# An attention and gated-recurrence kernel on one core: the centred key projection is formed from a mean of the keys, slab 0 is loaded by halves on two queues, and the orders are redone

**Profile.** The page is one execution under the profiler, slowest core; times in us unless marked ns, Lnnn a source line. Parts: engine busy times, 40 slices in busy tenths (PEclk is TensorE's granted clock), DMA queues, the critical chain, the costliest instruction groups (busy, mean ns, idle before and its releaser), DMA issues.

```text
span 103.6 us, 1890 instructions
## 1 busy us (share of the span) xinstructions
PE 97.7 (94%) x620; PEld 86.4 (83%) x620; DVE 74.6 (72%) x194; ACT 49.8 (48%) x107; POOL 33.6 (32%) x60
## 2 busy tenths in 40 slices
PE   6999999989999999999999999999999999999930
PEld 6999896979997789887888888999988888899920
DVE  0455598999999989996841899999923014798980
ACT  0516997336288970177316932643204163721630
POOL 5005329539881069670600007005000040000540
PEclk9999999999999999999999999999999999999997
DMA  2999999900000000000000000000200002400066
GB/s 33 276 366 427 403 399 387 331 32 0 9 0 3 0 0 0 0 0 6 0 0 0 0 0 0 3 0 6 101 0 0 0 0 82 171 6 28 23 206 199
DMA packets 5465, 9.06 MB, mean 87 GB/s; under 512 B 464, under 2 KB 3408, under 8 KB 5456
## 3 DMA queue, kind: packets, MB, share of 16 engines
q1 hardware_dynamic: 4448, 6.77, 18.3%
q10 hardware_dynamic: 1008, 2.18, 5.9%
HBM read 6.85 MB, written 2.10 MB: 86 GB/s over the span
## 4 chain that ended last, share of the span: by engine, by line
PE 71%; DMA 10%; DVE 9%; SPq 2%; POOL 2%; issue 1%; ACT 1%; DVEq 0%; POOLq 0%; ACTq 0%
PE p_ring L1068 33%; PE p_ring L1120 11%; DMA XX<-xx 10%; PE p_ring L1147 9%; PE p_ring L1129 5%; PE p_slab L1046 4%; PE p_scores L993 2%; PE p_slab L1035 1%; PE p_slab L1036 1%; DVE X L782 1%; DVE st L679 1%; PE p_slab L1171 1%; PE p_scores L1171 1%; DVE st L617 1%; PE p_probsT L1011 1%
## 5 line engine op out<-in xcount | busy, mean ns | idle before, releaser
L457 ACT ACTIVATE gate<-p_ring,bias 128x512 f32<-128x512 f32 x24 | 16.4, 691 | 27.7 <-PE p_ring L1129 21.0
L1068 PE MATMUL p_ring<-HT_hi,W_lo 128*128 128x512 f32 (+1 forms) x56 | 15.7, 364 | 0.0
L1068 PE MATMUL p_ring<-HT_hi,W_hi 128*128 128x512 f32 (+1 forms) x56 | 15.7, 369 | 0.0
L1068 PE MATMUL p_ring<-HT_lo,W_hi 128*128 128x512 f32 (+1 forms) x56 | 14.8, 363 | 0.0
L1068 PEld LDWEIGHTS p_ring<-HT_hi,W_lo 128*128 128x128 f32 x56 | 9.8, 188 | 1.7
L1068 PEld LDWEIGHTS p_ring<-HT_lo,W_hi 128*128 128x128 f32 x56 | 9.6, 188 | 1.4
L1068 PEld LDWEIGHTS p_ring<-HT_hi,W_hi 128*128 128x128 f32 x56 | 9.1, 189 | 1.3 <-issue 0.2
L717 DVE SCALAR_TENSOR_TENSOR add<-gate 128x512 f32<-128x512 f32 x8 | 5.5, 687 | 5.4 <-ACT gate L457 5.4
L340 POOL TENSOR_TENSOR U_lo<-U,U_hi 128x256 fp32r<-128x256 f32 x8 | 6.2, 803 | 9.4 <-ACT U_hi L487 6.2
L737 DVE SCALAR_TENSOR_TENSOR C_lo<-C,C_hi 128x512 fp32r<-128x512 f32 x8 | 5.4, 683 | 4.2 <-ACT C_hi L466 4.2
L360 POOL TENSOR_TENSOR XX<-head,XX 128x512 f32<-128x512 f32 x2 | 2.6, 1296 | 17.8 <-ACT head L472 17.8
(11 more groups left out here) (146 smaller groups left out, 228.1 us busy)
## 6 DMA issues: line engine op xcount, KB each, us to landing
X<-x SPq DMA_DIRECT2D x2, 512.0 KB, 10.2
XX<-xT SPq DMA_DIRECT2D x2, 512.0 KB, 6.9
out<-XX SPq DMA_DIRECT2D x3, 256.0 KB, 2.2
out<-X SPq DMA_DIRECT2D x3, 256.0 KB, 2.2
XX<-xx ACTq DMA_DIRECT2D x2, 256.0 KB, 6.4
XX<-xx SPq DMA_DIRECT2D x2, 256.0 KB, 6.1
XX<-xx SPq DMA_DIRECT2D x1, 512.0 KB, 10.3
XX<-xx ACTq DMA_DIRECT2D x1, 512.0 KB, 10.4
```

Source lines behind the costliest of these rows:

```text
L457: nc.scalar.activation(gate[:, q, oc], p_ring[n % RING][:], ACT.Tanh, bias=bias[:, c:c + 1], scale=1.0 if q == 2 else 0.5).then_inc(s_act, 1)
L1068: last = mm(bank[:, half(h)], w[:, k, q, oc * P:(oc + 1) * P], ht[:, STEPS * g + t, k, half(h)], start=(start and k == 0), stop=(stop and ...
```

**Old kernel.**

| | us |
|---|---|
| median of 3 runs | 104.78 (104.63 to 105.25) |
| profiled execution, its time | 105.29 |
| profiled execution, its span | 103.6 |
| busy TensorE matmul / VectorE / ScalarE / GpSimd | 97.7 / 74.6 / 49.8 / 33.6 |
| halves of slab 0's rows and transposes (256 KB each), issued 1.23, landed after | 5.5 (rows), 5.9 (transposes) |
| both parts of slab 1 landed | 12.94 |
| first scores matmul begins | 9.16 |
| one bn_aggr pair of a half slab | 0.30 |
| normalise_again(1) | 0.34 |
| last matmul ends | 99.22 |

**Reference program.**

```python
def xattn(proj_p, proj_q, W, b):        # proj_p: layernorm(x), (2, 1024, 256); proj_q: (2, 77, 256)
    trans_q = einsum('bqh,oh->bqo', proj_q, W) + b
    att = softmax(einsum('bph,bqh->bpq', proj_p, trans_q), axis=-1)
    att_vec = einsum('bpq,bqh->bph', att, proj_q)
    return relu(einsum('bph,oh->bpo', att_vec, W) + b)
def ffn(x, ...):                        # a recurrence over the 2 entries of the first axis
    c = broadcast(in_c)
    for xt in x:
        ft = sigmoid(xt @ wf.T + c @ uf.T + bf)
        it = sigmoid(xt @ wi.T + c @ ui.T + bi)
        gt = tanh(xt @ wc.T + c @ uc.T + bc)
        c = ft * c + it * gt
    return tanh(x @ wo.T + c @ uo.T + bo)
x = x + xattn(layernorm(x), ctx, W, b)
x = x + ffn(layernorm(x), ...)
```

**Change tried.** W centred by its column means (W_c) and the second projection with it go. In their place TensorE multiplies the row means of W with the keys, and the bias by 1/256, into one bank: T's mean over features for each key, the same in all partitions. ScalarE copies it, and VectorE subtracts it as it copies the first projection, for both halves of the features. Slab 0 is loaded as two transfers of 512 KB, each with the rows and the transposes of one half, one on SyncE's and one on ScalarE's queue. The lists of TensorE, VectorE, ScalarE and GpSimd are reordered throughout; the fillers are counted anew.

```diff
-        W_c = sb("W_c", [P, KC, D])
-        b_c = sb("b_c", [P, KC])
+        T_mean = sb("T_mean", [P, STEPS * KEYS])
...
-        p_tc = (p_slab[0], p_slab[1])
+        p_tmean = p_slab[0]
         p_rows = p_ring[2]
-        p_bmean = p_ring[1]
...
-            for h in range(2):
-                sp.dma_start(XX[:, 0, h, 0], xx[:, 0, h, 0]).then_inc(l_x[0, h], 16)
+            sp.dma_start(XX[:, 0, 0], xx[:, 0, 0]).then_inc(l_x[0, 0], 16)
...
             deviation1(1)
             w_lo(0, 0)
-            t_mixed()
+            w_lo(0, 1)
             deviation2(0, 0)
             deviation2(0, 1)
-            w_head_lo(0)
-            w_lo(0, 1)
             w_lo(0, 2)
             w_lo(1, 0)
+            deviation1(2)
+            t_mixed()
+            u_lo(1, 0)
...
-            for h in range(2):
-                act.dma_start(XX[:, 0, h, 1], xx[:, 0, h, 1]).then_inc(l_xT[f"0_{h}"], 16)
+            act.dma_start(XX[:, 0, 1], xx[:, 0, 1]).then_inc(l_x[0, 1], 16)
...
+            def t_mean():
+
+                act.wait_ge(s_tmps, 1)
+                nc.scalar.copy(T_mean[:], p_tmean[:, 0:STEPS * KEYS]).then_inc(s_tmean, 1)
 
             def t_copy(oc):
 
-                act.wait_ge(s_tps, KC)
+                act.wait_ge(s_tc, oc + 1)
...
+            t_mean()
             t_copy(1)
             t_copy(0)
-            tc_copy(1)
+            exponentials(0, 0)
+            u_hi(0)
             t_rows_copy()
-            u_hi(0)
-            exponentials(0, 0)
-            t_hi()
+            exponentials(0, 1)
             probs_T_copy(0, 0, 2)
-            exponentials(0, 1)
+            u_hi(1)
             w_hi(0)
             w_hi(1)
             probs_T_copy(0, 2, TILES)
             exponentials(1, 0)
             exponentials(1, 1)
+            t_hi()
             h_hi(0, 0)
-            w_head_hi()
+            probs_T_copy(1)
             h_hi(0, 1)
-            probs_T_copy(1)
             probs_hi_again(1)
+            exponentials(2, 0)
...
-            def w_centered(k):
-
-                dve.wait_ge(s_wmean, k + 1)
-                nc.vector.tensor_scalar(W_c[:, k], CW[:, k, 0:D], w_mean[:, k, 0:1], None,
-                                        ALU.subtract).then_inc(s_wc, 1)
-
-            def bias_centered():
-
-                dve.wait_ge(s_bmean, 1)
-                nc.vector.tensor_tensor(b_c[:], vec[:, V_ATTN:V_ATTN + KC], p_bmean[:, 0:1].to_broadcast([P, KC]),
-                                        ALU.subtract).then_inc(s_bc, 1)
-
             def tc_copy(oc):
 
-                dve.wait_ge(s_tcps, oc + 1)
-                dve.wait_ge(s_bc, 1)
-                nc.vector.tensor_scalar(Tc_T[:, oc], p_tc[oc][:, 0:STEPS * KEYS], b_c[:, oc:oc + 1], None,
-                                        ALU.add).then_inc(s_tc, 1)
+                dve.wait_ge(s_tps, oc + 1)
+                dve.wait_ge(s_tmean, 1)
+                nc.vector.scalar_tensor_tensor(Tc_T[:, oc], p_t[oc][:, 0:STEPS * KEYS], vec[:, V_ATTN + oc:V_ATTN + oc + 1],
+                                               T_mean[:], ALU.add, ALU.subtract).then_inc(s_tc, 1)
...
-            w_centered(0)
-            w_centered(1)
-            bias_centered()
+            tc_copy(0)
+            tc_copy(1)
             stats1(0, 0)
-            tc_copy(0)
             stats1(0, 1)
             score_max(0, 0, 2)
             max_scaled(0, 0, 2)
@@ -847,122 +826,122 @@
             normalise(0, 0, 2)
             stats1(1, 0)
             stats1(1, 1)
-            t_lo()
+            score_max(1)
             reciprocal(0, 2, TILES)
             normalise(0, 2, TILES)
-            score_max(1)
+            residual(0, 0)
             max_scaled(1)
-            residual(0, 0)
+            stats1(2, 0)
             stats2(0, 0)
             residual(0, 1)
             reciprocal(1)
             stats2(0, 1)
-            normalise_again(1)
             layernorm(0, 0)
             layernorm(0, 1)
             normalise(1)
+            normalise_again(1)
+            stats1(2, 1)
+            h_lo(0, 0)
             layernorm(0, 2)
             layernorm(0, 3)
+            t_lo()
             bias_first()
-            h_lo(0, 0)
+            probs_lo(1)
             score_max(2)
             h_lo(0, 1)
-            probs_lo(1)
...
+            output(0, TILES - 1, 1)
             head_bias(1, 1)
-            output(0, TILES - 1, 1)
             head_sum(1, 0)
+            head_sum(1, 1)
             head_bias(1, 2)
-            head_sum(1, 1)
             head_sum(1, 2)
             output(1, 1)
...
-                    pe.wait_ge(l_xT[f"0_{a // 2}"], 16)
+                    pe.wait_ge(l_x[0, a // 2], 16)
...
-            def fill(n, bank, free, count):
-
-                pe.wait_ge(free, count)
+            def fill(n, bank, free=None):
+
+                if free is not None:
+                    pe.wait_ge(free, 1)
...
-                pe.wait_ge(s_bc, 1)
...
+                n = STEPS * KEYS
                 for oc in range(KC):
-                    last = mm(p_bmean[:, 0:WIDE], mean_w[:], vec[:, V_ATTN + oc:V_ATTN + oc + 1].to_broadcast([P, WIDE]),
-                              start=(oc == 0), stop=(oc == KC - 1))
-                last.then_inc(s_bmean, 1)
-
-            def tc_transposed(k):
-
-                pe.wait_ge(s_wc, k + 1)
-                t_transposed(W_c, k, p_tc, s_tcps)
+                    mm(p_tmean[:, 0:n], mean_w[:], vec[:, V_ATTN + oc:V_ATTN + oc + 1].to_broadcast([P, n]),
+                       start=(oc == 0), stop=False)
+
+            def keys_mean(k):
+
+                pe.wait_ge(l_cw[k], 16)
+                pe.wait_ge(s_wmean, k + 1)
+                last = mm(p_tmean[:, 0:STEPS * KEYS], w_mean[:, k, 0:1].to_broadcast([P, P]), CW[:, k, D:],
+                          start=False, stop=(k == KC - 1))
+                if k == KC - 1:
+                    last.then_inc(s_tmps, 1)
...
-            keep_warm(35, p_ring[0])
+            keep_warm(28, p_ring[0])
+            bias_mean()
+            keys_mean(0)
             t_transposed(CW, 0, p_t, s_tps)
-            keep_warm(1, p_ring[0])
-            bias_mean()
+            keys_mean(1)
             t_transposed(CW, 1, p_t, s_tps)
-            tc_transposed(0)
-            tc_transposed(1)
-            fill(3, p_rows, s_bc, 1)
-            t_rows()
+            keep_warm(3, p_slab[1])
             scores(0, 0, 2)
-            fill(2, p_uc0, s_bc, 1)
             scores(0, 2, TILES)
             u_c0(0, 0)
-            fill(1, p_rows, s_trc, 1)
+            keep_warm(1, p_slab[1])
+            t_rows()
+            keep_warm(1, p_slab[1])
             u_c0(0, 1)
+            keep_warm(2, p_slab[1])
             u_c0(0, 2)
             probs_turn(0, 0, 2)
             scores(1)
             attend(0, 0)
+            u_c0(1, 0)
             probs_turn(0, 2, TILES)
-            u_c0(1, 0)
+            keep_warm(1, p_slab[1])
+            u_c0(1, 1)
             attend(0, 1)
-            u_c0(1, 1)
-            fill(1, p_rows, s_trc, 1)
+            fill(1, p_rows, s_trc)
             u_c0(1, 2)
+            fill(4, p_rows, s_trc)
             scores(2)
-            fill(1, p_rows, s_trc, 1)
             h_turn(0, 0)
+            fill(2, p_rows, s_trc)
             probs_turn(1)
-            h_turn(0, 1)
+            fill(1, p_rows, s_trc)
             gate_h(0, 0, 0, 0)
             gate_h(0, 0, 2, 0)
-            gate_h(0, 0, 1, 0)
+            gate_h(0, 0, 3, 0)
             gate_l(0, 0, 0, 0)
             gate_wlo(0, 0, 0, 0)
-            gate_l(0, 0, 1, 0)
-            gate_h(0, 0, 0, 1)
-            gate_h(0, 0, 3, 0)
-            gate_l(0, 0, 0, 1)
             gate_l(0, 0, 3, 0)
-            gate_wlo(0, 0, 1, 0)
-            attend(1, 0)
-            attend(1, 1)
+            h_turn(0, 1)
             gate_l(0, 0, 2, 0)
             gate_wlo(0, 0, 3, 0)
-            gate_wlo(0, 0, 0, 1)
+            gate_h(0, 0, 1, 0)
+            gate_l(0, 0, 1, 0)
             gate_h(0, 0, 3, 1)
             gate_wlo(0, 0, 2, 0)
+            attend(1, 0)
+            gate_wlo(0, 0, 1, 0)
+            gate_h(0, 0, 0, 1)
+            attend(1, 1)
+            gate_h(0, 0, 2, 1)
+            gate_l(0, 0, 0, 1)
             gate_h(0, 0, 1, 1)
             gate_l(0, 0, 1, 1)
+            gate_l(0, 0, 3, 1)
+            gate_wlo(0, 0, 0, 1)
+            gate_l(0, 0, 2, 1)
             gate_wlo(0, 0, 1, 1)
-            gate_h(0, 0, 2, 1)
-            gate_l(0, 0, 2, 1)
             gate_wlo(0, 0, 2, 1)
-            gate_l(0, 0, 3, 1)
             gate_wlo(0, 0, 3, 1)
+            scores(3)
             gate_h(0, 0, 4)
+            h_turn(1, 0)
+            h_turn(1, 1)
+            gate_h(0, 0, 5)
             gate_l(0, 0, 4)
-            gate_h(0, 0, 5)
+            gate_h(0, 1, 0)
+            probs_turn(2)
+            gate_l(0, 0, 5)
             gate_wlo(0, 0, 4)
-            h_turn(1, 0)
...
             head_w(1, 0, 0)
+            head_w(1, 0, 1)
```

(218 more changed lines are left out.)

7 lines of the change are left out of this document (1 added, 6 removed).

**After the run.** New time over old: 1.0174, so slower.

| | before | after |
|---|---|---|
| median of 4 runs, us | 104.70 (104.33 to 105.25) | 106.58 (106.27 to 106.83) |
| profiled execution: its time / its span, us | 105.29 / 103.6 | 106.61 / 104.9 |
| gates begin, us | 23.10 | 21.74 |
| last matmul begins, us | 98.83 | 100.06 |

The ratio of after to before is 1.0174, with a 95% interval of 1.0121 to 1.0226: the change made the kernel 1.7% slower. The profiled execution of before was 0.59 us above its median (105.29 against 104.70) and that of after 0.03 above its own. Lengths of stages can be compared between the two traces; of an absolute start up to 0.6 us may belong to that one execution of before. Of the executions of the kernel with the old loading put back, further down, one took 114.63 us at a granted clock of 0.924, and the other three took 107.25 to 107.48.

The account below looks back on a forecast made before the run. TensorE, busy for 72.90 of 72.90 us from 23.10 to 96.00, was taken as the bound, so only an earlier start or shorter tail could gain. 104.78 - 0.2 - 0.2 gave 104.4 us, range 103.1 to 105.4.

Parts of the forecast that it names:

- An earlier start of the dense stage, net of the moved transpose, brings about 0.2 us: Ahead of the gates: H about 0.4 us sooner; less the second transpose of H and stalls, net about 0.2 us.
- the moved transpose: Second transpose of H, moved behind the first gate passes into the dense stage: 0.44 us or more.
- slab 1's landing at 12.94 us: Ahead of the dense stage: the chain runs over slab 1's transfer, taken to land at 12.94 us.
- I allow 0.3 us for small stalls there: At H's second transpose in the dense stage, whose data come after h_lo and more statistics: 0.3 us of small stalls.
- The sum: Whole kernel: 104.78 less 0.2 for the net earlier start and 0.2 for the tail, so 104.4 us.
- Gates at 22.7 instead of 23.35: Start of the dense stage: TensorE begins the gates near 22.7 us instead of 23.35.
- The other way out named in the prediction: Just after the gates begin: h_lo, t_lo, probs_lo crowd VectorE; stalls of 0.3 us at three or four places, 105.4 us.
- The tail: After the dense stage: head_sum(1,1) no longer behind head_bias(1,2), so the last sum begins about 0.2 us earlier.

**Why the prediction was wrong.**

The forecast was 104.4 us, 0.3 below the time before, with a range up to 105.4; measured were 106.58, with a ratio of 1.0174. The main cause, outright: the new orders made TensorE wait at four places of its dense stage (the stretch from the first gate matmul on, in which it had no idle time before), 2.21 us in all. The largest, 1.06 us ahead of slab 1's attention, came for 0.73 us from one VectorE pass over four elements per partition, which took 1.31 us because it was held by a GpSimd pass that ran in the same moment. With that pass put into another form at the same place, and two short bias passes moved to the start of the list, the loss there was 0.33 us and the kernel took 105.47 us, ratio 1.0066.

- "An earlier start of the dense stage, net of the moved transpose, brings about 0.2 us": right in kind, too small. The gates began at 21.74 instead of 23.10. The prediction kept slab 1's landing at 12.94 us (its second part came at 13.1). It came at 11.6 and 12.0, since the new loading moved 358 GB/s between 3 and 5 us where the old one moved 281 in the same kernel, and since slab 1's transfers were issued 0.47 us sooner. With the old loading put back, the gates began 0.72 us later and the kernel took 107.43 us; with the new loading alone in the kernel before, it took 104.27 against 104.81. Part of the 1.36 us may belong to the profiled execution of before, which was 0.59 above its median. What the new centring of T brings by itself was not tried.
- "I allow 0.3 us for small stalls there": this is the step that failed. Measured were 2.21 us, of which 1.26 come within 4.7 us of the gates' start. The prediction summed VectorE's passes by their usual durations and looked at GpSimd only for when a deviation is ready. It did not lay the two new lists side by side, so it could not see that T_one (a GpSimd pass of 1.30 us over 128x512, moved from about 17.4 to 24.2 us) would fall on the scaling of the bias (0.17 us alone, 1.31 beside it).
- The sum left even that allowance out. Gates at 22.7 instead of 23.35 are 0.65 us sooner; less 0.44 for the transpose and 0.3 for stalls, the net is 0.09 us later and not 0.2 sooner, which would have given 104.7 us.
- The Trainium skill, "SBUF — State Buffer", section "Who interferes with whom", says that VectorE and GpSimd share one pair of ports under an exclusive lock, that against VectorE in a 2-port mode, which a tensor_scalar can enter, whoever issues first has the pair for the whole instruction and the other is blocked, and that a VectorE instruction with two SBUF inputs contends with a GpSimd instruction reading SBUF. The traces agree for T_one and for a subtraction of GpSimd over 128x256: three held passes were done at 25.54, 25.37 and 25.74 us, and the GpSimd passes beside them at 25.52, 25.35 and 25.73.
- The other way out named in the prediction, "stalls of 0.3 us at three or four places, 105.4 us", had the number of places right (four), but took 0.3 for what measured 0.20, 1.06, 0.44 and 0.51; it put the cause down to a crowded VectorE list. With the scaling passes moved behind the work that TensorE waits for, 0.73 of the 1.06 us went and the kernel took 105.80 us. The two passes by their usual durations are worth 0.3 us at most, so a crowded list does not allow for it. The 0.33 us left is T_one's own end.
- GpSimd's order was not looked at. A subtraction of 0.72 us stood ahead of slab 1's last deviation and one of 0.74 ahead of slab 2's, and VectorE's layernorms waited 0.59 and 0.68 us for them. Put behind the deviations, they took 0.32 us off TensorE's losses at these two places (0.44 to 0.38 and 0.51 to 0.25; the kernel took 106.12 us), less than the waits, because they then held the layernorms (1.14 and 1.07 us instead of 0.73 and 0.74).
- The tail was forecast to bring 0.2 us. The last sum began 0.55 us behind the last matmul's start, against 0.66 before, and the last store was issued 1.60 us behind it, against 1.68. Yet from the last matmul's start to the end it took 4.84 us, against 4.77 before: nothing came.

The two best kernels with the new orders, the one with the scaling in another form and the one with the moves in both lists, took 105.47 us each, still 0.7% more than before. In the first of them the dense stage still takes 77.33 us from the gates' start to the last matmul's start, against 75.71 with the old orders and the new loading: the moved transpose (0.44) and three losses left (0.21, 0.33 and 0.50). Its gates began only 0.73 us sooner by the two profiled executions (21.25 against 21.98). The new order bought a start and paid for it about twice inside the stage.

**What to carry to other kernels.**

When lists are reordered, lay the new VectorE list and the new GpSimd list side by side for the stretch where TensorE waits on either: a tiny VectorE pass that reads only SBUF, beside a long GpSimd pass, can cost what is left of the long one, whatever its own size. In a stage where TensorE is always busy, what holds the pass that it waits for is not made up later, and an earlier start of that stage is worth only what is not lost again inside it. A row whose time is many times that of the same form elsewhere in the trace is the first place to look.

**What the runs showed of the hardware.**

- A tensor_scalar over 128x4 took 0.16 to 0.17 us elsewhere in the traces, 1.31 when it came just behind the start of a GpSimd tensor_tensor of 128x512 (1.30 us), and 0.82 when it came 0.49 us behind that start; it ended within 0.02 us of the GpSimd pass each time. A scalar_tensor_tensor of the same size with its inputs in SBUF was held to 0.46 us beside a tensor_tensor of 128x256. A VectorE tensor_tensor with one input in PSUM, started 0.05 us behind such a pass, kept its 0.68 us.
- It goes the other way too. In the kernel before, GpSimd's tensor_scalar of 128x4 (0.19 us in its other runs in that trace) started at 14.94, behind VectorE's T_two with both inputs in SBUF (14.81 to 15.50), and took 0.61 us.
- Not every GpSimd pass holds: the power over 128x4 took GpSimd 1.01 us (23.24 to 24.25), and VectorE's T_two, with both inputs in SBUF, ran inside that time in its usual 0.68 us. The Trainium skill, "SBUF — State Buffer", section "Who interferes with whom", says that a VectorE instruction with two SBUF inputs contends with a GpSimd instruction that reads SBUF; for this pass the trace does not agree, and the measurement decides.
- Two transfers of 512 KB in place of four of 256 KB, with rows and transposes of one half side by side in memory, raised the rate between 3 and 5 us from 281 to 358 GB/s in the changed kernel and from 267 to 355 in the kernel before. The slab behind them landed 0.9 to 1.1 us sooner in the changed kernel, 0.47 of it by its earlier issue.
